# Expert weight splits on ScalarE and VectorE, aligned tiles, and moved selection work in a transformer kernel

## What was changed

1. The weight splits of experts 4 to 33 move from GpSimd to ScalarE (the high part, `expert_hi`) and VectorE (the rest, `expert_rest`), one expert in units 0 and 2 of every pair, for the pair that follows. GpSimd keeps experts 0 to 3; 2 and 3 wait for the last normalisation. The loops of both engines now hold two pairs.
2. Padding tiles (`place`) put the tiles of the last two blocks at set offsets modulo 512 bytes: 0 for most, 192 for `wo`.
3. In the last attention batch the statistics and normalisations are placed in smaller portions in front of and behind the split of the attention output (`extra`), and the selection of experts for the first 512 tokens goes behind the split of unit 1; the product of unit 0 goes ahead of the seventh tile's rest.
4. `c_rows` is laid out as half, quarter, expert, column. A half is stored with one DMA instead of four, a row is loaded as four pieces of 512 bytes per partition instead of one of 2,048, and the product with it reads it in four dimensions.

```diff
...

 from contextlib import ExitStack
...

+        gaps = itertools.count()
+
+        def place(residue, stage=es):
+            gap = (residue - -(-nc.sbuf_base // 32) * 32) % 512
+            if gap:
+                sb(f"gap{next(gaps)}", [P, gap // 4], F32, stage)
+
         def over(name, shape, at, dt=F32):
...

+        place(0)
         wq_p = pair("wq", [P, KD, NH * DH])
+        place(192)
         wo_p = pair("wo", [P, NH, D])
+        place(0)
         kvw_at = nc.sbuf_base
...
         rstd = sb("rstd", [P, T])
+        place(0)
         W1_p = pair("W1", [P, 1, EW])
...
         with ExitStack() as stage:
+            place(0, stage)
             bat_at = nc.sbuf_base
...
             with ExitStack() as part:
+                place(0, part)
                 KT = pair("KT", [P, NG, 4 * P], part)
...
                 qsc = sb("qsc", [P, 4, REP], F32, part)
+                place(0, part)
                 qt_at = nc.sbuf_base
...
                 pa = sb("pa", [P, 2, REP, 4 * P], F32, part)
+                place(0, part)
                 paT = pair("paT", [P, 4, GW], part)
...
             with ExitStack() as part:
+                place(0, part)
                 hT = sb("hT", [P, 2, 512], F32, part)
...
         w_hi = sem("w_hi")
+        wx_hi = sem("wx_hi")
         gate_done = sem("gate_done")
...

-        c_rows = nc.dram_tensor("c_rows", (E, T * P), F32, kind="Internal").ap()
+        c_rows = nc.dram_tensor("c_rows", (2, P // E, E, P), F32, kind="Internal").ap()

...
                 sp.wait_ge(c_turned, a + 1)
-                for q in range(4):
-                    rows = c_rows[:, a * 512:(a + 1) * 512].rearrange("e (t q j) -> q e t j", t=4, q=4)
-                    sp.dma_start(rows[q], cT[32 * q:32 * q + 32, 4 * a:4 * a + 4, :]).then_inc(s_row[a], 16)
-                sp.wait_ge(s_row[a], 64)
+                sp.dma_start(c_rows[a].rearrange("q e n -> (q e) n"),
+                             cT[:, 4 * a:4 * a + 4, :].rearrange("p t j -> p (t j)")).then_inc(s_row[a], 16)
+                sp.wait_ge(s_row[a], 16)

...
                 e, a = w % 2, w // 2
-                sp.dma_start(cb[:, e, a * 512:(a + 1) * 512],
-                             c_rows[bass.ds(2 * i + e - NSH, 1), a * 512:(a + 1) * 512].rearrange("e n -> (e n)").partition_broadcast(P)).then_inc(s_cb[w], 16)
+                sp.dma_start(cb[:, e, a * 512:(a + 1) * 512].rearrange("p (q n) -> p q n", n=P),
+                             c_rows[a, :, bass.ds(2 * i + e - NSH, 1), :].rearrange("q e n -> q (e n)").partition_broadcast(P)).then_inc(s_cb[w], 16)

...
                             pool.wait_ge(q_done, UB * B)
-                            split_expert(0, 0, 0, False)
+                            split_expert(0, 0, 0)
                         elif j == 6:
-                            split_expert(0, 1, 1, False)
+                            split_expert(0, 1, 1)
                         elif j == 7:
...

-            def split_expert(i, e, r, again=True):
+            def split_expert(i, e, r):
                 x = 2 * i + e
...
                 pool.wait_ge(s_exp[e], 16 * (i + 1))
-                if again:
-                    pool.wait_ge(y_done, 4 * i - 5 + e)
                 link(nc.gpsimd.tensor_tensor(parts[0][:, 0, :], W[:, e, :], numbers[:, 0:1].to_broadcast([P, EW]), ALU.mult), w_hi, x + 1)
...
             pool.wait_ge(o1_done, UB * B)
-            split_expert(1, 0, 2, False)
-            split_expert(1, 1, 3, False)
-            with pool.Fori(1, N // 2) as q:
-                for r in range(4):
-                    split_expert(2 * q + r // 2, r % 2, r)
-            split_expert(N - 1, 0, 0)
-            split_expert(N - 1, 1, 1)
+            pool.wait_ge(ln_done, 4 * T)
+            split_expert(1, 0, 2)
+            split_expert(1, 1, 3)

...
                 high(n, n % 2, False)
-            with act.Fori(1, N - 1) as i:
+            def expert_hi(i, e, r):
+                act.wait_ge(s_exp[e], 16 * (i + 1))
+                act.wait_ge(y_done, 4 * i - 5 + e)
+                nc.scalar.activation(ring[r][0][:, 0, :], W[:, e, :], ACT.Copy).then_inc(wx_hi, 1)
+
+            def pair_of_experts(i, r):
                 for v in range(4):
...
                     high(4 * i + v, v % 2, False)
+                    if v % 2 == 0:
+                        expert_hi(i + 1, v // 2, (r + 2 + v // 2) % 4)
+
+            pair_of_experts(1, 2)
+            with act.Fori(1, N // 2) as q:
+                pair_of_experts(2 * q, 0)
+                pair_of_experts(2 * q + 1, 2)
             for v in range(4):
...

+                def extra(j, side):
+                    if j == 0 and side == 0:
+                        v.wait_ge(x3_done, UB * b + 1)
+                        v.wait_ge(v_done, 4 * B)
+                        nc.vector.memset(val[:, :, E:E + 2], -5.0)
+                        nc.vector.memset(gmax[:, :, NGRP:NGRP + 4], -5.0)
+                    if j == 0 or j == 1 and side == 0:
+                        for t in (4 * j + 2 * side, 4 * j + 2 * side + 1):
+                            last = stats(t)
+                        if j == 1:
+                            chain(last)
+                    if j == 1 and side == 1:
+                        variances(0, 6)
+                    if 2 <= j <= 4:
+                        if j == 2 and side == 0:
+                            v.wait_ge(rstd_ready, 4)
+                            v.wait_ge(lnB_raw, B)
+                        normalise(2 * j - 4 + side, 2 * j - 3 + side)
+                    if j == 7 and side == 0:
+                        v.wait_ge(x3_done, UB * B)
+                        chain(stats(6))
+                        variances(6, 7)
+                        read_gates(0, 6, 1, 3, 0)
+                    if j == 7 and side == 1:
+                        v.wait_ge(rstd_ready, 5)
+                        normalise(6, 7)
+                        choose_groups(0, 4)
+
                 for j in js:
...
                         norm_rest(j - 3)
-                    if ending and j == 7:
-                        v.wait_ge(x3_done, UB * B)
-                        chain(stats(6))
-                        variances(6, 7)
-                        read_gates(0, 6, 1, 3, 0)
-                        choose_groups(0, 4)
-                        v.wait_ge(rstd_ready, 5)
-                        normalise(6, 7)
                     if s2:
...
                         sums(j + 1, 1)
+                    if ending:
+                        extra(j, 0)
                     if old:
...
                         rest(cut(OT, every), ps[:, 7, :]).then_inc(oT_lo, 1)
+                    if ending:
+                        extra(j, 1)
                     if old and new and 1 <= j <= 4:
...
                         keys_rest(2 if old else 0, NG)
-                    if ending and j == 0:
-                        v.wait_ge(x3_done, UB * b + 1)
-                        v.wait_ge(v_done, 4 * B)
-                        nc.vector.memset(val[:, :, E:E + 2], -5.0)
-                        nc.vector.memset(gmax[:, :, NGRP:NGRP + 4], -5.0)
-                        for t in range(6):
-                            last = stats(t)
-                        chain(last)
-                    if ending and j == 1:
-                        variances(0, 6)
-                    if ending and 2 <= j <= 4:
-                        if j == 2:
-                            v.wait_ge(rstd_ready, 4)
-                            v.wait_ge(lnB_raw, B)
-                        normalise(2 * j - 4, 2 * j - 2)
-                    if j == UB - 1 and ending:
-                        choose_experts(0, 4)
-                        multiply(0, 0)
                 if new:
...

+            def expert_rest(i, e, r):
+                x = 2 * i + e
+                v.wait_ge(w_split, x)
+                v.wait_ge(wx_hi, x - 3)
+                rest(cut(ring[r], every, 0, every), W[:, e, :]).then_inc(w_split, 1)
+
             def half(i, w):
...
                 v.wait_ge(s_cb[w], 16 * i)
-                nc.vector.tensor_tensor(hT[:, s, :], hT[:, s, :], cb[:, e, a * 512:(a + 1) * 512], ALU.mult).then_inc(c_mul, 1)
+                h4 = hT[:, s, :].rearrange("p (t q j) -> p t q j", t=4, q=4)
+                nc.vector.tensor_tensor(h4, h4, cb[:, e, a * 512:(a + 1) * 512].rearrange("p (q t j) -> p t q j", q=4, t=4), ALU.mult).then_inc(c_mul, 1)
                 v.wait_ge(c_mul, n - 3)
...
             variances(7, 8)
+            multiply(0, 0)
             last_rest(6)
-            act_rest(0, 0)
             v.wait_ge(rstd_ready, 6)
             normalise(7, 8)
+            act_rest(0, 0)
             multiply(1, 1)
...
             act_rest(1, 1)
+            choose_experts(0, 4)
             multiply(2, 0)
...
             choose_experts(4, 8)
-            with v.Fori(1, N - 1) as i:
+            def pair_of_experts(i, r):
                 for w in range(4):
                     half(i, w)
```

(8 more changed lines are left out.)

## The program it belongs to

```python
# attention with 16 heads and 4 key/value heads
q = rms_norm(x @ wq); k = rms_norm(x @ wk); v = x @ wv          # and the context's k, v, put in front
q, k = rope(q), rope(k)
out = softmax(q @ k.T * scale + causal) @ v @ wo
x = x + tanh(g_xattn[1]) * out

# mixture of experts: 32 experts in 8 groups, 6 chosen out of the 4 best groups, and one shared expert
scores = sigmoid(xf @ gate_w.T)
group_scores = scores.reshape(-1, 8, 4).max(-1);  4 groups by top_k
w, idx = top 6 of the scores in those groups;     w = w / w.sum() * 2.5
c = zeros((T, 32)).at[rows, idx].add(w)           # the gate: most entries are 0
act = silu(xf @ w11) * (xf @ w33)                 # for every expert and every token
y = einsum('tei,te,edi->td', act, c, w22)
shared = silu(xf @ sw1.T) * (xf @ sw3.T) @ sw2.T  # 256 wide: the kernel's experts 0 and 1
x = x + tanh(g_ffn[1]) * (y + shared)
```

## The kernel as it stood

| | |
|---|---|
| time, median of 3 runs | 915.38 us (914.0 to 916.62) |
| the profiled execution's own time | 919.41 us |
| its span | 917.6 us |
| TensorE (PE) matmul busy | 766.2 us, 84% |
| VectorE (DVE) busy | 637.4 us, 69% |
| ScalarE (ACT) busy | 391.0 us, 43% |
| GpSimd (POOL) busy | 423.6 us, 46% |
| chain that ended last, by engine | PE 54%, DVE 30%, ACT 6%, issue 5% |
| granted TensorE clock, mean | 0.939 |

### Profiler output for the unedited kernel

How to read it: one execution, slowest core, us unless ns; L and a number is a source line. 1 busy time by engine, 2 the same in 40 slices (tenths; PEclk the granted TensorE clock), 3 DMA queues, 4 the chain that set the end, 5 groups by cost and what they waited for, 6 DMA issues and landing times.

```text
span 917.6 us, 12030 instructions
## 1 busy us (share of the span) xinstructions
PE 766.2 (84%) x3764; PEld 591.4 (64%) x3764; DVE 637.4 (69%) x1092; ACT 391.0 (43%) x785; POOL 423.6 (46%) x420
## 2 busy tenths in 40 slices
PE   3605646599989999899989888988899989998998
PEld 2503323477776777677766776766677767776786
DVE  3896934567885679667796766666766776677645
ACT  1203313466655666567655555432222222222222
POOL 3065004455784559555793565343433443344330
PEclk9857758799999999999999999989999999999999
DMA  7312000000000000000001000123332333323321
GB/s 259 135 46 91 1 11 12 1 1 1 1 1 12 0 0 0 0 11 0 0 0 35 1 1 1 35 60 106 109 109 91 91 109 109 93 90 109 109 68 47
DMA packets 25885, 44.90 MB, mean 49 GB/s; under 512 B 3776, under 2 KB 10496, under 8 KB 25600
## 3 DMA queue, kind: packets, MB, share of 16 engines
q1 hardware_dynamic: 24320, 43.98, 15.1%
q10 hardware_dynamic: 1536, 0.56, 0.2%
HBM read 43.35 MB, written 1.18 MB: 49 GB/s over the span
## 4 chain that ended last, share of the span: by engine, by line
PE 54%; DVE 30%; ACT 6%; issue 5%; DMA 2%; SPq 1%; POOL 1%; DVEq 0%; ACTq 0%
PE ps L761 11%; PE ps L763 11%; PE ps L762 11%; DVE aT_lo L1292 4%; PE ps L975 3%; DVE hT L1551 3%; PE ps L913 3%; PE ps L987 3%; PE ps L1045 3%; PE ps L914 3%; PE ps L915 3%; DVE nmx L1382 3%; DVE paT_lo L1292 2%; PE ps L1021 2%; DVE aT L1325 1%
## 5 line engine op out<-in xcount | busy, mean ns | idle before, releaser
L530 POOL TENSOR_TENSOR W_hi<-kst,numbers 128x768 fp32r<-128x768 f32 x34 | 51.0, 1501 | 169.6 <-PE ps L915 169.6
L506 POOL TENSOR_TENSOR pa<-pa,rin 128x384 f32<-128x384 f32 (+1 forms) x64 | 62.4, 975 | 129.7 <-DVE rin L1400 129.7
L1292 DVE TENSOR_TENSOR aT_lo<-aT,aT_hi 128x512 fp32r<-128x512 f32 x68 | 87.4, 1285 | 47.3 <-ACT aT_hi L722 47.2
L722 ACT ACTIVATE aT_hi<-aT 128x512 fp32r<-128x512 f32 x68 | 43.0, 632 | 160.3 <-DVE aT L1325 160.3
L763 PE MATMUL ps<-lnT_hi,W_lo 128*128 128x512 f32 x272 | 108.4, 399 | 0.0
L761 PE MATMUL ps<-lnT_hi,W_hi 128*128 128x512 f32 x272 | 108.3, 398 | 0.0
L762 PE MATMUL ps<-lnT_lo,W_hi 128*128 128x512 f32 x272 | 108.1, 398 | 0.0
L617 ACT ACTIVATE pa<-ps,nbq,qsc 128x384 f32<-128x384 f32 (+1 forms) x128 | 91.8, 728 | 8.9 <-DVE nbq L1389 8.9
L1551 DVE TENSOR_TENSOR hT<-hT,cb 128x512 f32<-128x512 f32 x64 | 63.8, 996 | 43.8 <-ACT hT L716 43.0
L611 ACT ACTIVATE paT_hi<-ps 128x512 fp32r<-128x512 f32 x112 | 62.6, 597 | 69.0 <-PE ps L1045 68.8
L1292 DVE TENSOR_TENSOR paT_lo<-ps,paT_hi 128x512 fp32r<-128x512 f32 x112 | 73.5, 682 | 19.8 <-ACT paT_hi L611 19.6
(11 more groups left out here) (237 smaller groups left out, 1926.8 us busy)
## 6 DMA issues: line engine op xcount, KB each, us to landing
cb<-c_rows SPq DMA_DIRECT2D x64, 256.0 KB, 3.4
kst<-in_experts SPq DMA_DIRECT2D x34, 384.0 KB, 4.0
stag<-in_wq SPq DMA_DIRECT2D x2, 1024.0 KB, 8.4
stag<-in_wo SPq DMA_DIRECT2D x2, 1024.0 KB, 5.5
X<-in_x SPq DMA_DIRECT2D x4, 256.0 KB, 4.8
ctxT<-in_ctxT_in SPq DMA_DIRECT2D x1, 1024.0 KB, 12.7
ctx_sb<-in_ctx_in SPq DMA_DIRECT2D x1, 1024.0 KB, 15.6
ctB<-in_ctxT_in SPq DMA_DIRECT2D x4, 256.0 KB, 2.6
```

Source lines behind the costliest of these rows:

```text
L506: nc.gpsimd.tensor_tensor(pa[:, s, i, 0:n], pa[:, s, i, 0:n], rin[:, s, i:i + 1].to_broadcast([P, n]), ALU.mult).then_inc(pn_done, 1)
L1292: return nc.vector.tensor_tensor(parts[1], src, parts[0].bitcast(F32), ALU.subtract)
```

## Measured

New time over old: 0.9617, so faster.

The kernel after takes 881.05 us (median of 4 runs, 879.45 to 882.36) and the one before 915.51 us beside it. The ratio is 0.9617, with a 95% interval of 0.9595 to 0.9639, so 34.5 us are gone.

The account below looks back on a forecast made before the run. TensorE was taken to bound the expert stage, stalling only where GpSimd splits an expert. The sum was 915.4 - 20 - 3 - 4 - 2 = 886.4 us, predicted as 886 us, range 876 to 897 us.

Parts of the forecast that it names:

- four gains: 20 us expert-stage waits, 3 us collisions in selection and one split, 4 us selection moved into idle time, 2 us statistics spread.
- two zeros: Tile offsets and row loads in 512-byte pieces: both were given no term in the sum.
- The collisions with GpSimd: Expert stage: GpSimd's splits stretch VectorE's operations; ending this takes back 20 us of TensorE waits, plus 3 us at 612-626 us.
- The work that moved: Expert loop: ScalarE gets about 0.9 us, VectorE about 1.0 us, twice in four units, taken up by idle time and slack.
- The strongest way to the other side: Extra work falls into the gate-to-down-product chain: 57 us less 29 gained, some 943 us; slower by over 0.3% at 0.04.
- Offsets, "no term": SBUF-only operations of different tiles all take 0.69 us alone, so alignment has nothing to save.
- The order in the last batch: Statistics and normalisations spread over the last attention batch: 2 us; separately, at the head, selection moves into VectorE's idle time: 4 us.
- Gate rows, "units of slack": Row loads in 512-byte pieces have units of slack, with DMA at a third, so no cost was counted.

## Afterwards

### Why the forecast of 886 us was right, and which of its steps missed

The time after is 881.05 us, 34.5 us less than before. The forecast was 886 us, the sum of four gains (20, 3, 4 and 2 us) and of two zeros. The main cause is the end of the collisions between VectorE and GpSimd, 21.6 of the 34.5 us, and its size was right within 1.4 us. That the sum came within 5 us is in part luck: two gains missed or sized too small, of about 8 us each (offsets and order), and a cost of about 10 us (gate rows) that was put at nothing mostly cancelled.

**The collisions with GpSimd: right, and the main cause.** The forecast took TensorE's 21.0 us of waits between 620 and 880 us for the work of GpSimd's splits, and gave back 20 us there and 3 in the selection. With those splits alone put back on GpSimd the kernel took 902.6 us, 21.6 us more than after, and between 640 and 860 us TensorE waited 16.2 us in 12 waits, where the kernel after has none. The mechanism is read off the timeline of before, where GpSimd splits an expert:

```profile
748.12 1.47 POOL L530 TENSOR_TENSOR W_hi<-kst,numbers 128x768 fp32r<-128x768 f32 x1 [10.71 <-PE ps L915]
749.67 2.19 POOL L531 TENSOR_TENSOR W_lo<-kst,W_hi 128x768 fp32r<-128x768 f32 x1
```

One rest of VectorE runs from 748.18 to 750.14 us while GpSimd's high part ends at 749.59, and the gate product from 750.21 to 752.41 while GpSimd's rest ends at 751.86. Each ends 0.55 us after GpSimd, whatever the overlap: it did not run slowly, it stood still. Products with one operand in PSUM took 687 ns in the mean before and 686 after. The Trainium skill has this rule: on the page "SBUF — State Buffer", under "Terms", VectorE and GpSimd share one port pair that is held for a whole instruction, so that the loser "fully blocks". The trace agrees, with the 0.55 us behind GpSimd's end both times.

One part was counted twice. The 21.0 us hold one wait of 4.3 us, at 626.72 us, that comes after the selection, whose stretched operations the forecast took as 3 us more; the other 13 waits are 16.7 us. And the collisions did not all go: the change holds the splits of experts 2 and 3 back on GpSimd until the last normalisation, and there they stretch two operations of the first selection from 0.17 and 0.29 us to 1.82 and 1.50. The forecast did not have these 2.9 us.

**The work that moved: right.** The forecast put ScalarE's part at 0.9 us and VectorE's at 1.0 us and both into idle time. They measured 0.83 and 0.96 us, and from 640 to 840 us TensorE is busy without a gap (200.00 of 200 us).

**The strongest way to the other side, 943 us because that work would fall into the chain, did not come.** TensorE would have to wait for it in every pair of experts, and from 640 to 840 us it waits for nothing.

**Offsets, "no term": wrong, 7.8 us.** The step was an inference from VectorE: its operations took 0.69 us whatever the offsets, so alignment had nothing to save. VectorE's operations indeed did not change (0.69 us), but matmuls did, from one every 0.2325 us to one every 0.2267. Without the padding the kernel took 888.85 us, with 431 matmuls in 100 us of gapless work instead of 443. With all tiles 96 bytes higher it took 879.9 us, so no multiple of 512 is needed, and equal offsets are enough; which tiles must agree was not tried. The forecast took TensorE's distance as fixed, and never asked whether 0.2325 us was as short as it gets.

**The order in the last batch: sized too small, 2 us forecast for some 10.** The last maximum of attention came 12.4 us earlier, about 11 us of it in the last batch, and putting the old order back moved it 10.1 us. The forecast counted some of VectorE's own time that would leave the chain, and nothing for TensorE. Before, six statistics in one piece stand in front of a row maximum (VectorE's timeline):

```profile
506.66 2.02 DVE L1159 BATCH_NORM_STATS2 st<-X 128x6 f32<-128x256 f32 x6
508.71 0.96 DVE L1382 TENSOR_REDUCE nmx<-ps 128x2 f32<-128x768 f32 x1
```

TensorE then stood still for 2.12 us, until 511.46, and the granted clock between 500 and 520 us was 0.91. Three times in the batch (at 514, 540 and 568 us) it was at the lower level (1.2 GHz), where matmuls of 512 columns start 0.43 us apart. After the change the clock stays at 1.00 there. From the start of the batch to the last maximum (480 to 576 us before, 478 to 564 after) TensorE's waits went from 10.9 to 4.8 us, and the mean granted clock from 0.95 to 1.00; 5% of 96 us is 4.8 us, an estimate of what the clock took. So some 6 of the 10 us are waits and the rest goes with the clock; with the order alone put back both returned, 11.1 us of waits and 0.95. With the order alone put back the clock fell to 0.91 and 0.83 in two of the four slices of 20 us. With order and gate rows both put back the kernel took 885.0 us, against 871.3 us with the gate rows alone put back, so the order is worth 13 to 14 us in all, head included, where the forecast had 6.

**Gate rows, "units of slack": wrong, it costs 9.7 us.** With store, load and product as before the kernel took 871.3 us. The forecast looked at the steady loop, where a row indeed has several units of time: it landed in 8.8 us instead of 3.5 (medians) and nobody waited. It did not look at the start, where rows are wanted as soon as the selection has made them and the queue holds two row loads and two weight loads. There the second store landed after 8.2 us instead of 2.9, its loads came 6 us later, and VectorE waited 4.2 us. It had waited 5.4 us just before for an expert's weights, whose load came late beside the slow rows, and the third product with a row started at 620.60 us instead of 610.46. The earlier selection is what uncovered it: with the new rows the better order gained 4.5 us, with the old rows 13 to 14, and with the old order the new rows cost 0.5 us. The forecast added the two parts as if they were independent.

The Trainium skill's page "DMA: Bandwidth & Descriptors", section "Specifications", gives 512 bytes as the smallest transfer for line rate. The measurements differ from what one would take from it: between 700 and 800 us, for 11.1 to 11.3 MB, the DMA engines were busy 50.1% of the time in the kernel after, with rows in 512-byte pieces, and 35.1% with the 2,048-byte pieces put back, so these decide.

**The sum again, by what was measured:** splits 21.6, offsets 7.8, order 13 to 14, gate rows -9.7, together some 33 us of the 34.5. The order's term is the one measured with the old rows; with its 4.5 us beside the new rows the sum would be 24, since the two parts act on each other.

### What to carry to other kernels

When a VectorE operation takes two or three times as long as its twin, look at what GpSimd runs beside it and where both end. If the one ends right behind the other, as here, move the work to another engine; to move it in time only may let it meet the next operation, as the two splits held back did. When a bounding engine shows no gaps, its own distance between instructions is the next thing to question: change the tiles' offsets and count the instructions in 100 us. When one part of a change brings work earlier, follow what that work needs (here a store, a queue and a load) from its new time, because another part may have made exactly that slower.

### What the runs showed of the hardware that I had not expected

Float32r matmuls of 128 x 128 by 512 with a new weight tile each started 0.2267 us apart with the operand tiles of the experts at equal offsets modulo 512 bytes (all at 0, or all at 96) and 0.2325 us with mixed ones, at a granted clock of 1.00 in both. Undisturbed VectorE operations took the same time in both.

Row loads of 256 KB, the same bytes, landed in 3.5 us (median) with 2,048-byte pieces and in 8.8 us with 512-byte pieces; the weight loads beside them, which did not change, went from 3.1 to 5.7 us.
